# Head attention two tiles ahead with its first reduction on TensorE; a mixture's rows scattered in token order; combine and norm in one stage

### What does this kernel compute?

```python
def layer_norm(x, eps=1e-05):
    m = jnp.mean(x, axis=-1, keepdims=True)
    v = jnp.var(x, axis=-1, keepdims=True)
    return (x - m) / jnp.sqrt(v + eps)

def head_attention(x):                       # layer 1; H = 16 heads of Dh = 8
    q = x @ Wq + bq
    kv = (x @ Wdown + bdown) @ Wup + bup     # k and v; q and k are rotated by position
    att = jnp.einsum('bthd,btgd->bthg', q, k) / jnp.sqrt(Dh)
    att = jax.nn.softmax(att, axis=-1)
    out = jnp.einsum('bthg,btgd->bthd', att, v).reshape(B, T, D)
    return out @ Wout + bout

def mixture(x):                              # layer 2; 8 experts, the two best for each token
    probs = softmax(x @ gate_w)
    topw, topi = top_k(probs, 2)
    topw = topw / topw.sum(-1)
    # for each chosen expert: out += topw * (gelu(x @ w1_e) @ w2_e)

# each layer:
h = layer_norm(x) * (1 + ca) + sa
x = x + ga * attention(h)
h = layer_norm(x) * (1 + cb) + sb
x = x + gb * mixture(h)
```

### What does the change do?

Head attention: the products of q and k lie with the dimension outermost, and TensorE sums them by eight products with the identity into one PSUM tile, in place of VectorE's reduction. GpSimd takes 11 and 10 of the 16 heads in place of 13 and 13. The first products run two tiles ahead, with three buffers of PSUM and of products and four of q, k and v. The bias of q joins the bias row of k and v, and the output's bias and gate are applied by ScalarE. The weights are loaded during the norm ahead of the stage.

Layer 2's mixture: GpSimd scatters each block of results by indirect DMA to the rows of its tokens (a copy for each choice), and the combine reads them by plain DMA. Combine and the next norm become one stage by tiles of 512, for layers 1 and 2: ScalarE weighs the first choice, VectorE the second. Layer 1 still gathers by indirect DMA. The helper that works out the rows of the slots was part of layer 3's mixture and is now shared.

```diff
+def rows_of_slots(dve, nc, token, scratch, to_i, from_i, listed):
+    nc.vector.tensor_scalar(scratch[:, :], token[:, :], 0.0, 2.0 * TOK + 1.0, ALU.is_equal, ALU.mult).then_inc(listed, 1)
+    dve.wait_ge(listed, 1)
+    nc.vector.scalar_tensor_tensor(scratch[:, :], token[:, :], -1.0, scratch[:, :], ALU.add, ALU.add).then_inc(listed, 1)
+    dve.wait_ge(listed, 2)
+    nc.vector.tensor_copy(to_i[:, :], scratch[:, :]).then_inc(listed, 1)
+    dve.wait_ge(listed, 3)
+    nc.vector.tensor_scalar(from_i[:, :], to_i[:, :], TOK - 1, None, ALU.bitwise_and).then_inc(listed, 1)
...
+def stage_combine_norm(c, from_layer, gates, layer, k_shift, k_scale, sync=None, pool_=None, index=None):
...
+        got, first, both = sb("got", [P, 4, 2, 4, P]), sb("first", [P, 2, 4, P]), sb("both", [P, 2, 4, P])
+        sq, lv, xn, eps = sb("sq", [P, 2, TILE]), sb("lv", [P, 2, TILE]), sb("xn", [P, 2, TILE]), sb("eps", [P, 1])
+        tr_ps, xc_ps, var_ps = psum("tr_ps", 2), psum("xc_ps", 4), psum("var_ps", 2)
...
+        if index is None:
+            got_in, landed = [sem(f"got_in{t}") for t in range(NT)], 16 * 2
+        else:
+            got_in, landed = c.gathered, 16 * 8 * (c.mixtures + 1)
+            c.mixtures += 1
...
+                if index is None:
+                    sp.wait_ge(c.scattered, c.scatters)
+                    for t in range(NT):
+                        if t >= 4:
+                            sp.wait_ge(both_ready, 4 * (t - 3))
+                        for choice in range(2):
+                            row = choice * TOK + t * TILE
+                            sp.dma_start(got[:, t % 4, choice, :, :],
+                                         c.back[row:row + TILE, :].rearrange("(k p) d -> p k d", p=P)).then_inc(
+                                             got_in[t], 16)
+                if sync:
+                    sync(sp)
+            @block.gpsimd
+            def _(pool):
+                if index is not None:
+                    for k in range(KT):
+                        if k % 4 == 0 and k >= 16:
+                            pool.wait_ge(both_ready, k - 12)
+                        for choice in range(2):
+                            nc.gpsimd.indirect_dma_start(
+                                got[:, k // 4 % 4, choice, k % 4, :], None, c.back[0:2 * TOK + 16 * P, :],
+                                bass.IndirectOffsetOnAxis(index[:, choice, k:k + 1], 0)).then_inc(c.gathered[k // 4], 16)
+                if pool_:
+                    pool_(pool)
...
+            @block.tensor
+            def _(pe):
+                def turn(t):
+                    pe.wait_ge(both_ready, 4 * t + 4)
+                    if t >= 2:
+                        pe.wait_ge(x_ready, t - 1)
+                    for j in range(4):
+                        mm = nc.tensor.transpose(tr_ps[:, t % 2, j * P:(j + 1) * P], both[:, t % 2, j, :], c.ident[:, :])
+                    mm.then_inc(turned, 1)
...
+                for k in range(NT + 2):
+                    if k < NT:
+                        turn(k)
+                    if 1 <= k <= NT:
+                        center(k - 1)
+                    if k >= 2:
+                        variance(k - 2)
...
+                def weigh_first(t):
+                    act.wait_ge(got_in[t], landed)
+                    if t >= 2:
+                        act.wait_ge(both_ready, 4 * (t - 1))
+                    for j in range(4):
+                        k = 4 * t + j
+                        nc.scalar.activation(first[:, t % 2, j, :], got[:, t % 4, 0, j, :], ACT.Copy,
+                                             scale=gates[:, 0, k:k + 1]).then_inc(first_ready, 1)
...
+                nc.scalar.preload_act_table_set(LN_EXP_SET)
+                act.wait_ge(eps_set, 1)
+                weigh_first(0)
+                for k in range(NT + 2):
+                    if k + 1 < NT:
+                        weigh_first(k + 1)
+                    if 1 <= k <= NT:
+                        square(k - 1)
+                    if k >= 2:
+                        deviation(k - 2)
+            @block.vector
+            def _(dve):
...
+                nc.vector.memset(eps[:, :], LN_EPS).then_inc(eps_set, 1)
+                for k in range(NT + 3):
+                    if k < NT:
+                        weigh_both(k)
+                    if 1 <= k <= NT:
+                        add_to_x(k - 1)
+                    if k >= 3:
+                        normed(k - 3)
+                dve.wait_ge(h_ready, NT)
...
-        stage_dispatch(c, "r2", E, index, gates, token, prefetch, of_block=of_block)
+        stage_dispatch(c, "r2", E, index, c.gates, token, prefetch, of_block=of_block, by_row=True)
...
+            xs, xt, out = sb2("xs", [P, 3, U, P]), sb2("xt", [P, 2, TILE]), sb2("out", [P, TURNS, U, P])
+            empty, to_i, from_i = sb2("empty", [P, NB]), sb2("to", [P, NB], I32), sb2("from", [P, NB], I32)
...
-                for i in range(TURNS):
+                def fetch(i):
                     if i >= 3:
                         pool.wait_ge(x_turned, i - 2)
                     for u in range(U):
                         n = i * U + u
                         nc.gpsimd.indirect_dma_start(
                             xs[:, i % 3, u, :], None, c.sent[0:TOK, :],
-                            bass.IndirectOffsetOnAxis(token[:, n:n + 1], 0)).then_inc(c.fetched[i % 3], 16)
+                            bass.IndirectOffsetOnAxis(from_i[:, n:n + 1], 0)).then_inc(c.fetched[i % 3], 16)
                         c.fetches[i % 3] += 16
-            @block.sync
-            def _(sp):
+                def send(i):
+                    pool.wait_ge(out_ready, i + 1)
+                    for u in range(U):
+                        n = i * U + u
+                        nc.gpsimd.indirect_dma_start(
+                            c.back[0:2 * TOK, :], bass.IndirectOffsetOnAxis(to_i[:, n:n + 1], 0), out[:, i, u, :], None,
+                            bounds_check=2 * TOK - 1, oob_is_err=False).then_inc(c.scattered, 16)
+                        c.scatters += 16
+                pool.wait_ge(listed, 4)
+                for i in range(3):
+                    fetch(i)
                 for i in range(TURNS):
-                    sp.wait_ge(out_ready, i + 1)
-                    at = i * U * P
-                    sp.dma_start(c.back[at:at + U * P, :].rearrange("(u p) d -> p u d", p=P),
-                                 out[:, i % 2, :].rearrange("p (u d) -> p u d", d=P)).then_inc(stored[i % 2], 16)
-                for k in range(2):
-                    sp.wait_ge(stored[k], 16 * (TURNS // 2))
+                    if i + 3 < TURNS:
+                        fetch(i + 3)
+                    if i:
+                        send(i - 1)
+                send(TURNS - 1)
...
+                rows_of_slots(dve, nc, token, empty, to_i, from_i, listed)
...
-                    if n % U == 2 and n > U:
...
+                    if n % U == 0 and n:
+                        copy_out(n // U - 1)
...
-        stage_combine(c, tag, 2, index, gates, c.back[0:NB * P, :])
...
-        stage_combine(c, tag, 1, index, gates, c.back[0:NB * P, :])
...
-    POOL1, POOL2 = 13, 13
+    POOL1, POOL2 = 11, 10
...
+        adaln(c, 1, SA, CA, weights)
         lat = sb("lat", [33, 2, TILE])
-        qk, vd = sb("qk", [P, 3, 2, P]), sb("vd", [P, 3, HD, HEADS])
-        pr1, pr2 = sb("pr1", [P, 2, HEADS, HEADS, HD]), sb("pr2", [P, 2, HEADS, HD, HEADS])
+        q, kd, vd = sb("q", [P, 4, P]), sb("kd", [P, 4, HD, HEADS]), sb("vd", [P, 4, HD, HEADS])
+        pr1, pr2 = sb("pr1", [P, 3, HD, HEADS, HEADS]), sb("pr2", [P, 2, HEADS, HD, HEADS])
...
+            shape = [P, HD, h1 - h0, HEADS]
+            q = q[:, h0 * HD:h1 * HD].rearrange("p (h d) -> p d h", d=HD)
+            return eng.tensor_tensor(pr1[:, n % 3, :, h0:h1, :], q.unsqueeze(3).to_broadcast(shape),
+                                     kd[:, n % 4, :, :].unsqueeze(2).to_broadcast(shape), ALU.mult)
...
-                        pe.wait_ge(share2, n - 1)
-                    ps, here = qkv_ps[:, n % 2, :, :], lat[:, u % 2, j * P:(j + 1) * P]
+                    if n >= 3:
+                        pe.wait_ge(share2, n - 2)
+                    ps, here = qkv_ps[:, n % 3, :, :], lat[:, u % 2, j * P:(j + 1) * P]
                     nc.tensor.matmul(ps[:, 0, :], c.h_t[:, n * P:(n + 1) * P], wq[:, :], start=True, stop=False,
                                      skip_group_check=True)
-                    nc.tensor.matmul(ps[:, 0, :], one[:, 0:P], bq[:, :], start=False, stop=True, skip_group_check=True)
-                    nc.tensor.matmul(ps[:, 1:3, :], here, wkv[:, :, :], start=False, stop=True,
+                    nc.tensor.matmul(ps[:, 0:3, :], here, wqkv[:, :, :], start=False, stop=True,
...
+                def scores(n):
+                    pe.wait_ge(pool1, n + 1)
+                    pe.wait_ge(share1, n + 1)
+                    if n >= 2:
```

(168 more changed lines are left out.)

108 lines of the change are left out of this document (39 added, 69 removed).

### What does the profiler show before the change?

One profiled execution on the slowest core, in us unless ns is written; L12 is line 12 of the kernel. 1 busy time (PEld: TensorE's weight loads), 2 busy tenths in 40 slices (PEclk: granted clock), 3 DMA queues, 4 the chain that ended last, 5 costly groups with the idle time before them and its releaser, 6 DMA issues. The chain is left out here.

```text
span 2524.0 us, 31564 instructions
## 1 busy us (share of the span) xinstructions
PE 1892.3 (75%) x11422; PEld 1137.2 (45%) x11489; DVE 1448.0 (57%) x2089; ACT 875.1 (35%) x1571; POOL 1071.7 (42%) x684
## 2 busy tenths in 40 slices
PE   5888888765999455558881498879715799878799
PEld 3333333222359222227661266679702466537554
DVE  0589898996641688876452365623225466635134
ACT  2655556432321311133230333535404245354221
POOL 0768686860000588851656333154275112011320
PEclk9899999998985555566895699679957799876799
DMA  4434333431000000002242100212221566413011
GB/s 166 140 127 143 126 142 127 148 119 68 1 1 1 3 0 0 1 0 84 73 84 57 31 1 1 100 44 66 48 53 45 126 156 164 112 34 133 25 60 59
DMA packets 100376, 181.14 MB, mean 72 GB/s; under 512 B 18105, under 2 KB 66117, under 8 KB 96030
## 3 DMA queue, kind: packets, MB, share of 16 engines
q1 hardware_dynamic: 89921, 158.09, 19.8%
q0 software_dynamic: 10304, 21.04, 3.7%
HBM read 139.87 MB, written 38.90 MB: 71 GB/s over the span
## 5 line engine op out<-in xcount | busy, mean ns | idle before, releaser
L2991 POOL TENSOR_TENSOR ma_dbu<-ma_dtu,ma_bsb 128x1024 f32<-128x1024 f32 x128 | 300.9, 2357 | 116.6 <-DVE ma_state L3029 116.5
L3029 DVE TENSOR_TENSOR_SCAN ma_state<-ma_da_ps,ma_dbu 128x1024 f32<-128x1024 f32 x128 | 292.2, 2283 | 65.6 <-ACT ma_da_ps L2838 65.2
L2706 PE MATMUL ma_y_ps<-ma_hc,ident 128*128 128x512 f32 x512 | 246.8, 604 | 1.1 <-DVE ma_hc L3038 1.1
L1317 POOL TENSOR_TENSOR h_pr<-h_qk 128x1664 f32<-128x1664 f32 x32 | 117.5, 3673 | 305.2 <-ACT h_vd L1398 305.2
L2838 ACT ACTIVATE ma_da_ps<-ma_dt,ma_a 128x512 f32<-128x512 f32 x256 | 169.4, 685 | 164.8 <-DVE ma_state L3029 164.5
L554 POOL DMA_INDIRECT m_got<-slots_back,m_index x128 | 121.5, 949 | 107.2 <-ACTq L549 68.8
L3038 DVE TENSOR_TENSOR ma_hc<-ma_state,ma_c_ps 128x1024 f32<-128x1024 f32 x128 | 156.2, 1220 | 16.1 <-PE ma_c_ps L2691 10.7
L2448 DVE TENSOR_REDUCE L3a_neg<-L3a_mx_ps 128x4 f32<-128x512 f32 x128 | 88.0, 688 | 100.5 <-PE L3a_mx_ps L2279 100.3
L591 PE MATMUL m_c_tr_ps<-ident,m_both 128*128 128x128 f32 x64 | 17.8, 435 | 159.7 <-DVE m_both L578 159.7
L2706 PEld LDWEIGHTS ma_y_ps<-ma_hc,ident 128*128 128x128 f32 x512 | 98.7, 193 | 84.9 <-issue 64.5
L2691 PE MATMUL ma_c_ps<-ma_bc,ma_pick 96*128 96x512 bf16 x256 | 78.7, 389 | 73.2 <-DVE ma_hc L3038 73.1
(11 more groups left out here) (408 smaller groups left out, 4494.2 us busy)
## 6 DMA issues: line engine op xcount, KB each, us to landing
ma_bsb<-ma_b_rows SPq DMA_DIRECT2D x128, 512.0 KB, 3.6
m_w<-in_m_w SPq DMA_DIRECT2D x6, 2048.0 KB, 12.5
slots_back<-m_out SPq DMA_DIRECT2D x38, 256.0 KB, 2.4
L3a_q<-L_q_parts SPq DMA_DIRECT2D x48, 192.0 KB
L3a_k<-L_k_parts SPq DMA_DIRECT2D x48, 192.0 KB
L_out<-L3a_o_sb SPq DMA_DIRECT2D x32, 256.0 KB, 3.5
slots_sent<-r_rows SPq DMA_DIRECT2D x24, 256.0 KB, 2.5
spread<-zeros SPq DMA_DIRECT2D x4, 1024.0 KB, 10.1
```

What stands on the lines that cost most here:

```text
L1317: return eng.tensor_tensor(pr1[:, n % 2, h0:h1, :, :], q.unsqueeze(2).to_broadcast(shape), k.unsqueeze(1).to_broadcast(shape), ALU.mult)
L2706: mm = nc.tensor.matmul(y_ps[:, t, :], c.ident[:, :], hc[:, n % 2, part_of(t)], start=False, stop=(j % NS == NS - 1))
L2991: tt(dbu[:, n % 3, :], dtu[:, h, :], bsb[:, n % 4, :], ALU.mult).then_inc(S["dbu_ready"], 1)
L3029: nc.vector.tensor_tensor_scan(state[:, n % 2, :], da_of(n).rearrange("p t n -> p (t n)"), dbu[:, n % 3, :], 0.0, ALU.mult, ALU.add).then_ ...
```

### How long did it take before?

| | |
|---|---|
| time, median of 3 runs | 2523.16 us (2510.88 to 2523.5) |
| the profiled execution | 2525.91 us, span 2524.0 us, granted clock 0.819 |
| busy share of the span | PE 75%, PEld 45%, DVE 57%, ACT 35%, POOL 42% |
| head attention: first and last products of q and k | 844.0 and 1094.6 us |
| layer 1: first gather, first centring of the norm, first projection of the next attention | 1333.9, 1420.7, 1441.3 us |
| layer 2: first fetch, first gather, last gather, next norm, first window projection | 1657.0, 1823.1, 1902.1, 1909.9, 1936.5 us |

### What did the forecast say?

GpSimd and VectorE were taken to bound the head stage's tiles together, with TensorE 53% busy at a 0.50 clock. The terms summed as 2523 - 53 - 8 - 49 - 15 = 2398 us, predicted as 2400, range 2370 to 2450.

### Faster or slower?

Run time went down by 4.5%.

The changed kernel takes 2403.28 us (median of 4 runs, 2400.66 to 2413.46) against 2519.5 us (median of 4 runs, 2510.88 to 2523.5): a ratio of 0.9551, 95% interval 0.9511 to 0.959. The profiled execution took 2403.21 us, its span is 2401.3 us, 122.7 us less than the 2524.0 us of before, and the mean granted clock went from 0.819 to 0.885.

The account below looks back on a forecast made before the run.

Parts of the forecast that it names:

- Head attention: Head stage: moving the 2.24 us reduction off VectorE and resharing the products saves 53 us over 32 tiles.
- The tile of 6.45 us: Head stage: expected time of a tile after the change, down from 8.1 us, with TensorE granted a high clock.
- VectorE's new load: Head stage: VectorE falls from about 7.2 to about 5.8 us a tile, without the reduction but with wider product shares.
- The clock: Head stage: TensorE, made fuller by sixteen passes a tile, is granted a high clock instead of 0.50.
- the strongest case for slower: Head stage: TensorE stays at the 0.50 clock, a tile takes 11.1 us, 2547 us in all; slower given 0.04.
- Price of a pass: Head stage, TensorE: 256 columns cost 425 ns at the low clock; sixteen passes 6.8 us, 3.4 at twice that clock.
- Loading the weights earlier: Ahead of the head stage: loading the weights during the norm saves about 8 us.
- Layer 2's mixture: Second mixture: scatters lengthen GpSimd's work to about 182 us, but gathers and norm become a 40 us pipeline; 49 us saved.
- Layer 1's mixture: First mixture: the gathers stay, the norm behind them shrinks from about 28 us to 13; 15 us saved.
- The sum: Whole kernel: savings of 53, 8, 49 and 15 us taken from 2523 give 2398 us, predicted as 2400.

### Why was the prediction right in its sum, and which term missed?

The forecast was faster, 2400 us, by four terms: 53 us from the head attention, 8 from loading its weights earlier, 49 from layer 2's mixture, 15 from layer 1's. Measured: 2403.28 us, 0.9551 of the time before (0.9511 to 0.959). Term by term:

- **Head attention, 53 us forecast, 58.1 measured.** The main cause of the whole outcome: VectorE's 2.24 us reduction of every tile became eight products with the identity on TensorE, and this stage holds half of the whole gain of 116 us. Before, VectorE spent about 7.2 us and GpSimd 7.3 of a tile's 8.08; after, a tile takes 6.26 us. With the reduction put back on VectorE, in the layout in which it costs 2.28 us, the tile went to 7.68 us with VectorE 98% busy, the stage grew by 48.4 us and the kernel took 2453.23 us, 50 us more. (VectorE kept its larger shares of the products there, 0.6 us a tile more than before the change.) The smaller shares of GpSimd (11 and 10 heads for 13 and 13) are worth 16.6 us of the stage and the second tile of distance 12.4, each by undoing it alone. The three add up to 77 us, more than 58, so they are not independent: with the reduction back VectorE was full, with the old shares GpSimd was. The tile of 6.45 us that was forecast was set some 0.5 us above GpSimd's 5.9 without a reason for that distance. GpSimd came to 5.59, as its first product took 2.71 us in the new layout and not the 3.1 of a mere scaling, and the tile stands 0.67 above it. VectorE's new load was forecast at about 5.8 us, though the forecast's own terms give 7.2 - 2.24 + 0.67 = 5.6, and 5.6 was measured.
- **The clock.** The forecast took it that a TensorE with 16 more passes a tile would be granted the higher clock; the strongest case for slower was that it stays at 0.50, with 11.1 us a tile and 2547 us. This step held. The granted clock in the stage went from 0.50, at 53% busy, to 0.94 over the whole stage and 1.0 at its end, at 87% busy, and with the sums back on VectorE it was 0.50 again with TensorE 45% busy. At the low clock the 16 passes alone were estimated at 6.8 us, more than the whole tile of 6.26 us; no run held the clock down with the passes in place. The Trainium skill, page "TensorE: Matmul & The Clock Gate", section "What's actually happening", says that the clock gate is throttled by default and that activity releases it, between 1.2 and 2.4 GHz with nothing between; the trace agrees, in that the windows of this stage show 0.50 before the change and 0.95 to 1.0 after it, but for its first 8 us.
- **Price of a pass.** 256 columns were put at 425 ns at the low clock and half of that at the high one, 3.4 us a tile. The 512 new instructions were busy 120.8 us over 32 tiles, 3.8 us a tile: somewhat dearer.
- **Loading the weights earlier, 8 us forecast, 2.4 measured.** This step missed. The 7.3 us in which TensorE waited for the weights overlapped the barrier and two small VectorE writes for which TensorE also waits; in the changed kernel TensorE still stands 5.1 us ahead of its first product, until VectorE's small writes behind the barrier are done. A wait was taken for a saving without asking what ends second.
- **Layer 2's mixture, 49 us forecast, 41.6 measured.** The mechanism held: 72 fetches and 72 scatters keep GpSimd at work for 186 of the 192.7 us there, the products stretch from 162.7 to 187.1 us, and the 80 us of gathers and the separate norm become a pipeline. GpSimd's stretch and that pipeline were each some 5 us longer than forecast, 192.7 and 45.2 us in place of 188 and 40 (which end at 1885, though the forecast wrote 1887). In the pipeline 5 us pass between the end of the last scatter and the first load, at the barrier. With the slot-order store and the gathers put back in the joined stage the kernel took 2428.5 us, and this stretch 271.7 us of the original 279.5: so most of the 41.6 us came with taking the gathers out from between the products and the norm. Joining combine and norm gave only 7.8 there, but 19 us of GpSimd's memsets stood behind the gathers in that run, and by comparison with layer 1's same stage, which has none there, an estimated 11 us of delay go with them. So the 33.8 us between the two are the price of the gathers together with what they push back, and 7.8 us is not the worth of the joining alone.
- **Layer 1's mixture, 15 us forecast, 13.5 measured.** Here the gathers stay and only the joined stage is new: the norm of one tile is worked out while the next tile's rows are gathered, and only the last tiles' work remains behind the last gather. From the start of the last gather to the end of the last norm write it was 27.9 us and is 14.5, where the forecast had about 28 and 13. No run undid the joining in this layer.
- **The sum.** Its nearness to the result is in part luck. The four terms measured 115.6 us together, against 125 forecast, and the medians of the two kernels differ by 116.2. The forecast started from a median of three runs that lies 3.5 us above that of four and rounded its 2398 us up, and so an excess of 9 us in the savings left only 3.3 in the time.

What stays open: what sets the 6.26 us now. VectorE, GpSimd and TensorE are each busy 85 to 87%. VectorE waits 19.6 us in all for the scores, 6.2 of them at the start and the rest in seven waits, one for each further group of 512 tokens, where TensorE's order also holds the output projection and the down-projection of k and v; taking that away was not tried. Nor was the unchanged end of the program looked into, from the window attention on: it was 9.1 us shorter, and in the traces of this same code it varies by 19 us.

### What carries over to other kernels?

Where two engines share a loop and a third stands half idle, price the move on the third at both of its clocks, and look whether the move itself lifts the clock: here TensorE at 53% and 0.50 took over VectorE's sum at 87% and nearly 1.0. After such a move rebalance the shares and the distance too: here, with the sum already moved, they were worth 16.6 and 12.4 us of the stage. A scatter that hides behind products can be worth its own GpSimd time even when it stretches the products (24 us here), if it removes a serial gather (80 us) behind them. And look at what else stands in the queue of the engine that gathers: with 19 us of memsets behind the last gather, the norm and the next stage came some 11 us later than in the layer without them.

### What did the runs show of the hardware?

- VectorE's sum over the innermost axis of 2048 elements took 2.28 us with the eight summands side by side and 3.61 us with them 1,024 bytes apart. The Trainium skill, page "SBUF — State Buffer", section "Door 1: The DMA port swizzle (why `[64,N]` ≈ `[32,N]`)", says that SBUF is read in lines of 16 bytes and that an access which crosses into a new line pays for it; the two runs agree with it in direction, but they do not show that lines are the reason.
- GpSimd's product of q and k over the same 1408 elements took 3.13 us with the dimension innermost (runs of 8) and 2.71 us with the heads innermost (runs of 16). So the layout that is good for GpSimd's product here is the one that is bad for VectorE's sum.
- VectorE's norm write of 128x512 elements took 0.55 us as a rule, but 1.7 to 3.5 us while GpSimd's memset of 11x4096 elements ran: three times in the kernel before (3.52, 3.10 and 3.10 us), once in the changed kernel (1.73) and four times with the gathers put back in layer 2 (2.0 to 3.1). VectorE's multiplication just ahead of each, which reads one operand from PSUM, stayed at 0.67 to 0.69 us. In the first and the third of these kernels the last slow write ended 0.28 us after the last memset. No run took the memsets away.
